# Spreading v by scaled ScalarE copies and normalising rows in two GpSimd instructions in a Macaron block (FFN, linear attention, FFN)

**Profile.** The page is one execution under the profiler, slowest core; times in us unless marked ns, Lnnn a source line. Parts: engine busy times, 40 slices in busy tenths (PEclk is TensorE's granted clock), DMA queues, the critical chain, the costliest instruction groups (busy, mean ns, idle before and its releaser), DMA issues.

```text
span 147.1 us, 4491 instructions
## 1 busy us (share of the span) xinstructions
PE 126.6 (86%) x1895; PEld 102.5 (70%) x1895; DVE 97.2 (66%) x252; ACT 82.8 (56%) x141; POOL 74.5 (51%) x73
## 2 busy tenths in 40 slices
PE   5999999478999939999995399998797996899892
PEld 5989798355598716767983277587565785679791
DVE  4897898685685799048939941895277478329611
ACT  4275662478884753578647066795457692270540
POOL 7442387999528799200299790007970009502400
PEclk9999999999999995699999658999999999999999
DMA  3898003970092000005600000091002000020022
GB/s 101 265 231 185 10 0 143 314 114 4 4 343 91 0 0 4 0 4 191 237 7 4 2 0 4 0 370 62 4 0 71 4 4 0 4 71 0 2 76 71
DMA packets 10652, 11.04 MB, mean 75 GB/s; under 512 B 772, under 2 KB 6920, under 8 KB 10632
## 3 DMA queue, kind: packets, MB, share of 16 engines
q1 hardware_dynamic: 10192, 10.55, 23.6%
q10 hardware_dynamic: 440, 0.20, 0.5%
HBM read 2.36 MB, written 1.05 MB: 23 GB/s over the span
## 4 chain that ended last, share of the span: by engine, by line
POOL 32%; PE 30%; issue 21%; DVE 12%; ACT 2%; POOLq 0%; DVEq 0%
POOL xn L1007 13%; POOL v_blocks L1035 8%; POOL rstd L999 6%; PE wide L332 4%; PE G L306 4%; PE wide L384 3%; POOL x_b L1011 3%; DVE stats L794 3%; POOL x_bout L1011 2%; PE G L315 2%; PE SO L343 2%; PE SO L358 2%; DVE feat L833 2%; PE G L297 2%; ACT expo L646 2%
## 5 line engine op out<-in xcount | busy, mean ns | idle before, releaser
L833 DVE SCALAR_TENSOR_TENSOR feat<-expo,wide 128x1024 f32<-128x1024 f32 x32 | 38.9, 1219 | 30.4 <-ACT expo L646 30.3
L646 ACT ACTIVATE expo<-wide,minus_one 128x1024 f32<-128x1024 f32 x32 | 35.7, 1115 | 16.8 <-PE wide L332 16.8
L999 POOL TENSOR_TENSOR rstd<-var_eps,minus_half 128x4 f32<-128x4 f32 (+1 forms) x15 | 13.6, 907 | 54.3 <-DVE var_eps L805 54.3
L332 PE MATMUL wide<-qk_packed,proj_padded 128*128 128x512 f32 x64 | 24.1, 462 | 3.9 <-DVE feat L833 2.3
L306 PE MATMUL G<-w,hidden 128*128 128x128 f32 x208 | 26.8, 277 | 0.0
L306 PEld LDWEIGHTS G<-w,hidden 128*128 128x128 f32 x208 | 25.4, 191 | 1.1
L629 ACT ACTIVATE hidden<-G,b_cols 128x512 f32<-128x512 f32 (+1 forms) x25 | 16.0, 649 | 9.6 <-PE G L299 9.2
L1007 POOL TENSOR_SCALAR xn<-x,mean,rstd 128x128 f32<-128x128 f32 x24 | 18.7, 794 | 0.6
L1035 POOL TENSOR_TENSOR v_blocks<-v_rows,own_block 128x2176 f32<-128x2176 f32 x4 | 15.6, 3888 | 4.5 <-ACT v_rows L640 4.5
L343 PE MATMUL SO<-feat 128*32 128x32 f32 x1024 | 15.8, 202 | 1.8 <-DVE feat L833 1.7
L297 PE MATMUL G<-xnT_hi,w_hi 128*128 128x512 f32 (+1 forms) x25 | 12.1, 485 | 4.4 <-DVE xnT_lo L820 4.4
(11 more groups left out here) (104 smaller groups left out, 209.1 us busy)
## 6 DMA issues: line engine op xcount, KB each, us to landing
qk_packed<-qk_hi SPq DMA_DIRECT2D x16, 256.0 KB, 2.5
qk_packed<-qk_lo SPq DMA_DIRECT2D x8, 256.0 KB, 2.5
qk_packed<-sixteenth SPq DMA_DIRECT2D x2, 512.0 KB, 6.3
x_in<-in_L_attn_x_dram SPq DMA_DIRECT2D x3, 256.0 KB, 4.6
out_dram<-x SPq DMA_DIRECT2D x3, 256.0 KB, 2.3
w<-in_L_ffn_W_dram SPq DMA_DIRECT2D x2, 256.0 KB, 4.2
x_in<-in_L_attn_x_dram SPq DMA_DIRECT2D x2, 128.0 KB, 2.3
out_dram<-x SPq DMA_DIRECT2D x2, 128.0 KB, 1.8
```

Of the source, the lines that this page charges most:

```text
L332: mm = pe.matmul(wide[n % 2][:, s, tokens(c)], proj_padded[:, s, h, :], qk_packed[:, c % 2, h, tokens(c)], start=True, stop=True)
L646: nc.scalar.activation(expo[:, n % 2, :, tokens(c)], wide[n % 2][:, :, tokens(c)], ACT.Exp, bias=minus_one[:, 0:1]).then_inc(exp_done, 1)
L833: nc.vector.scalar_tensor_tensor(out=feat[:, n % FEAT_BUFS, :, tokens(c)], in0=expo[:, n % 2, :, tokens(c)], scalar=1.0, in1=wide[n % 2][: ...
L999: nc.gpsimd.tensor_tensor(rstd[k][:, part], var_eps[k][:, part], minus_half[:, 0:n], ALU.pow).then_inc(rstd_ready[k], 1)
```

**Old kernel.**

- time, median of 3 runs: 149.37 us (149.12 to 150.77)
- the profiled execution: 149.0 us, of which its span is 147.1 us
- PE busy: 126.6 us (86% of the span), 1895 matmuls
- DVE busy: 97.2 us (66%), 252 instructions
- ACT busy: 82.8 us (56%), 141 instructions
- POOL busy: 74.5 us (51%), 73 instructions
- mean granted clock of TensorE: 0.953

**Computes.**

```
x = x + 0.5 * ffn(layernorm(x))                      # A: W2.T relu(W1.T xn + b1) + b2, inner size 512
x = x + attention(layernorm(x)) @ w_out.T + b_out    # 8 heads of 16; in blocks of 32 rows
x = x + 0.5 * ffn(layernorm(x))                      # B: the same weights as A

layernorm(x) = (x - mean) / sqrt(var + 1e-5)         # no scale, no shift
attention, per head h and block of 32 rows:
  qp = elu(q @ proj[h]) + 1 ; kp = elu(k @ proj[h]) + 1        # 16 -> 128 features
  out = qp @ (kp.T @ v) / (qp @ kp.sum(rows) + 1e-8)
```

**Modification.**

- **v**: `v_rows` and POOL's `spread_v` are gone. ACT writes `v_blocks` straight from PSUM in four scaled copies a chunk, one for each block of 32 rows, with a column of `own_block` as the scale; two of them stand in the fill of step 4 and two in that of step 5. `mix` counts four of them. The columns beside v are written once, ahead of the loop, by one POOL instruction.
- **Normalising on POOL**: instead of four `tensor_scalar` of one tile there are two `tensor_tensor` over all four tiles, with the per-row numbers repeated along the row: subtract the mean, wait for that, multiply by the root. PE waits once for all four tiles.
- **Statistics**: `bn_aggr` on each tile and one addition of eps take the place of the six small instructions.
- **Fills**: FFN A's and FFN B's first products move forward by a step or so (all four of a chunk are in steps 0 to 3), the second products stand in steps 4 and 5 (chunks 0, 1) or 4 to 7 (chunk 2). For chunk 3, the statistics move from step 5 to step 2 of chunk 0 and the turn of its rows from step 0 of chunk 1 to step 5 of chunk 0. FFN A's residual with the statistics behind it moves from step 6 to step 5. The turn of chunk 0's rows for FFN B moves from step 7 to step 6 of chunk 1.
- POOL's queue holds the rest in the same order.

The diff, cut to its core (declarations, the parts of ACT's fills that follow PE's moved products, and renamed arguments are left out):

```diff
-        def normed_before(k, u, on_vector):
-
-            return sum(b - a for v, (_, a, b) in enumerate(SETS[k][:u]) if (v in VECTOR_SETS[k]) == on_vector)
+        def normed_before(k, u):
+
+            return sum(b - a for v, (_, a, b) in enumerate(SETS[k][:u]) if v in VECTOR_SETS[k])
+
+        def normed_on_pool(k, u):
+
+            return sum(1 for v in range(u) if v not in VECTOR_SETS[k])
...
                     if u in VECTOR_SETS[k]:
-                        wait(pe, xn_ready[k], normed_before(k, u, True) + n + 1)
-                    else:
-                        wait(pe, xn_pool[k], normed_before(k, u, False) + n + 1)
+                        wait(pe, xn_ready[k], normed_before(k, u) + n + 1)
+                    elif n == 0:
+                        wait(pe, xn_pool[k], normed_on_pool(k, u) + 1)
                     mm = pe.transpose(bank[:, t * P:(t + 1) * P], xn[k][:, t, :], ident[:, :])
...
                 if h == 0:
-                    wait(pe, v_spread, c + 1)
+                    wait(pe, v_spread, NB * (c + 1))
+                    wait(pe, tails_set, 1)
...
             def fill_before(c, s):
 
-                u = set_of(c + 2)
                 if s == 5 and c < 2:
-                    ffn_down(0, u, 1, GC)
+                    ffn_down(0, set_of(c + 2), 2, GC)
                 if s == 5 and c == 2:
-                    wait(pe, v_ready, c + 2)
-                    ffn_up(1, 0, 3, GA)
+                    ffn_down(1, 0, 1, GC)
                 if s == 5 and c == 3:
                     ffn_down(1, 1, 1, GA)
...
                 if s == 0 and c == 1:
-                    wait(pe, hidden_ready[0], NI * u)
-                    turn_normed(0, u, GB)
+                    ffn_up(0, u, 0, GA)
                 if s == 1 and c == 0:
                     ffn_up(0, u, 1, GA)
                 if s == 1 and c == 1:
                     wait(pe, x1_ready, u)
                     turn_attn(0, GC)
-                    wait(pe, v_ready, 2)
-                    ffn_up(0, u, 0, GA)
-                if s == 2:
-                    if c == 0:
-                        wait(pe, x1_ready, u)
-                    else:
-                        wait(pe, xn_lo[0], u + 1)
+                    ffn_up(0, u, 1, GB)
+                if s == 2 and c == 0:
+                    wait(pe, x1_ready, u)
                     turn_normed(1, u - 1, GB)
+                    wait(pe, hidden_ready[0], NI * u + 2)
+                    ffn_up(0, u, 2, GA)
                 if s == 2 and c == 1:
+                    wait(pe, hidden_ready[0], NI * u + 2)
+                    turn_normed(1, u - 1, GB)
                     out_product(0, GC)
-                    wait(pe, hidden_ready[0], NI * u + 1)
-                    ffn_up(0, u, 1, GA)
+                    ffn_up(0, u, 2, GA)
                 if s == 3:
                     qk_product(u - 1, 0, GB)
-                    if c == 0:
-                        wait(pe, hidden_ready[0], NI * u + 1)
-                    else:
+                    if c == 1:
                         wait(pe, x2_ready, 1)
                     qk_product(u - 1, 1, GC)
-                    wait(pe, hidden_ready[0], NI * u + 2)
-                    ffn_up(0, u, 2, GA)
+                    wait(pe, hidden_ready[0], NI * u + 3)
+                    ffn_up(0, u, 3, GA)
                 if s == 4:
-                    wait(pe, hidden_ready[0], NI * u + 3)
+                    wait(pe, hidden_ready[0], NI * u + 4)
                     v_product(c + 1, GA)
-                    wait(pe, qk_lo_ready, 2 * (c + 1) + 1)
-                    ffn_up(0, u, 3, GB)
                     wait(pe, qk_lo_ready, 2 * (c + 1) + 2)
                     ffn_down(0, u, 0, GC)
+                    ffn_down(0, u, 1, GC)
                 if s == 5:
-                    ffn_down(0, u, 2, GC)
-                if s == 6:
                     ffn_down(0, u, 3, GC)
-                if s == 7 and c == 1:
-                    wait(pe, v_ready, 3)
-                    turn_normed(2, 0, GA)
+                if s == 5 and c == 0:
+                    wait(pe, qk_lo_ready, 4)
+                    turn_normed(0, set_of(3), GB)
+                if s == 6 and c == 1:
+                    turn_normed(2, 0, GB)
...
             def fill_third(s):
 
                 if s == 0:
-                    wait(pe, hidden_ready[0], NI * (set_of(3) + 1))
-                    ffn_up(1, 0, 0, GB)
+                    ffn_up(1, 0, 0, GA)
                 if s == 1:
                     wait(pe, x1_ready, set_of(3) + 1)
                     turn_attn(1, GC)
-                    ffn_up(1, 0, 1, GA)
+                    ffn_up(1, 0, 1, GB)
                 if s == 2:
-                    wait(pe, hidden_ready[1], 1)
+                    wait(pe, hidden_ready[1], 2)
                     turn_normed(1, set_of(3), GB)
                     out_product(1, GC)
+                    ffn_up(1, 0, 2, GA)
                 if s == 3:
                     qk_product(set_of(3), 0, GB)
                     wait(pe, x2_ready, 2)
                     qk_product(set_of(3), 1, GC)
+                    wait(pe, hidden_ready[1], 3)
+                    ffn_up(1, 0, 3, GA)
                 if s == 4:
-                    wait(pe, hidden_ready[1], 2)
+                    wait(pe, hidden_ready[1], 4)
                     v_product(3, GA)
-                    wait(pe, qk_lo_ready, 2 * 3 + 1)
-                    ffn_up(1, 0, 2, GB)
-                if s == 5:
                     wait(pe, qk_lo_ready, 2 * 3 + 2)
                     ffn_down(1, 0, 0, GC)
                 if s == 6:
-                    ffn_down(1, 0, 1, GC)
-                    wait(pe, hidden_ready[1], 3)
+                    ffn_down(1, 0, 2, GC)
                     turn_normed(2, 1, GB)
                 if s == 7:
-                    ffn_down(1, 0, 2, GC)
                     ffn_down(1, 0, 3, GC)
...
-            def v_copy(c, bank):
+            def v_spreading(c, bank, part):
                 wait(act, v_sum, c + 1)
-                wait(act, v_spread, c)
-                nc.scalar.copy(v_rows[:, 0:TILES[c], :, 0:HD].rearrange("p t h d -> p (t h) d"),
-                               bank[:, tokens(c)].rearrange("p (th d) -> p th d", d=HD)).then_inc(v_ready, 1)
+                wait(act, mixed, HEADS * (c - 1))
+                for j in part:
+                    nc.scalar.mul(v_blocks[:, c % 2, 0:TILES[c], :, j, 0:HD].rearrange("p t h d -> p (t h) d"),
+                                  bank[:, tokens(c)].rearrange("p (th d) -> p th d", d=HD),
+                                  own_block[:, j:j + 1]).then_inc(v_spread, 1)
...
                 if s == 4:
-                    v_copy(c + 1, GA)
-                    relu(0, u, 3, GB)
-                if s == 7 and c == 1:
-                    normed_hi(2, 0, GA)
+                    v_spreading(c + 1, GA, range(0, 2))
+                if s == 5:
+                    v_spreading(c + 1, GA, range(2, NB))
+                if s == 5 and c == 0:
+                    normed_hi(0, set_of(3), GB)
+                if s == 6 and c == 1:
+                    normed_hi(2, 0, GB)
...
-            act.wait_ge(rows_set, 2)
-            v_copy(0, SO)
+            act.wait_ge(masks_set, 2)
+            v_spreading(0, SO, range(NB))
...
-                n, base, part = len(tiles), 4 * u, slice(tiles.start, tiles.stop)
+                n, base, part = len(tiles), 3 * u, slice(tiles.start, tiles.stop)
                 wait(dve, turned[k], u - 1 if len(tiles) < NT else u)
                 for t in range(n):
                     bn = nc.vector.bn_stats(stats[k][:, tiles[t], :], src[:, t, :])
                 bn.then_inc(stat_part[k], 1)
-                even, odd = stats[k][:, part, 0:3], stats[k][:, part, 3:6]
                 wait(dve, stat_part[k], base + 1)
-                nc.vector.tensor_tensor(gap[k][:, part], even[:, :, 1], odd[:, :, 1], ALU.subtract)
-                nc.vector.tensor_tensor(both[k][:, part, :], even[:, :, 1:3], odd[:, :, 1:3], ALU.add).then_inc(stat_part[k], 1)
+                for t in tiles:
+                    bn = nc.vector.bn_aggr(moments[k][:, t, :], stats[k][:, t, :])
+                bn.then_inc(stat_part[k], 1)
                 wait(dve, stat_part[k], base + 2)
-                nc.vector.tensor_tensor(gap_sq[k][:, part], gap[k][:, part], gap[k][:, part], ALU.mult)
-                nc.vector.tensor_scalar(mean[k][:, part], both[k][:, part, 0], 0.5, None, ALU.mult)
-                nc.vector.tensor_scalar(spread[k][:, part], both[k][:, part, 1], 1.0 / D, EPS, ALU.mult, ALU.add).then_inc(stat_part[k], 1)
-                wait(dve, stat_part[k], base + 3)
-                nc.vector.scalar_tensor_tensor(out=var_eps[k][:, part], in0=gap_sq[k][:, part], scalar=0.25,
-                                               in1=spread[k][:, part], op0=ALU.mult, op1=ALU.add).then_inc(stat_part[k], 1)
```

(54 more changed lines are left out.)

42 lines of the change are left out of this document (17 added, 25 removed).

**After the run.** The kernel now needs 8.8% less time.

The changed kernel takes **136.59 us** (median of 4 runs, 136.59 to 136.78) against 149.64 for the kernel before (4 runs beside it): ratio 0.912, 95% interval 0.907 to 0.918. Its profiled execution took 136.6 us with a span of 134.8 and a mean granted clock of 0.997; that of before took 149.0 and 147.1. Some executions of a kernel are over 1.5% longer than its fastest, at a lower granted clock; medians here take them in, ratios leave them out.

The account below looks back on a forecast made before the run. TensorE was taken as the bound, idling at two seams behind VectorE statistics held by GpSimd's tensor_tensor, then at half clock. Terms summed to -9.4 us: 149.0 to 139.6, plus 0.4 for the median, 140.0; range 137.0 to 146.0.

Parts of the forecast that it names:

- Ahead of the loop: Before the loop, shorter statistics were to save 0.3 us (plus 0.3 to minus 0.5).
- First seam: Heads 8 to 9, chunk 0 to 1: turn, idle and slow clock gone (6.4 us), new waits back; net minus 5.0.
- half of 6.1 us: Heads 8 to 9: PE's 6.1 us of work at clock 0.50 was to halve, gaining 3.05 us.
- Chunk 1, steps 1 to 4: One more relu in step 2 was to delay scores_copy: plus 0.4 us (0 to 1).
- Second seam and chunk 2: Heads 16 to 17: idle and slow clock gone, net minus 5.1 us; chunk 2, step 6: wait 1.8 for 2.1, minus 0.3.
- The step that failed: Price of each of the two normalising tensor_tensor, taken from x_b: 1.28 us (0.92 to 2.24), with a handover 2.65.
- Chunk 3, step 0: FFN B's first product waits for normed_lo behind feature(25), with one ffn_down between instead of two: plus 0.9 us.
- slower: Normalising tensor_tensor takes 2.24 us, FFN B's turns wait and the clock falls after each: 154.1 us; chance 0.06.
- should nothing new wait: Condition given for a time under 137 us, chance 0.02.
- It doesn't do what it says: The seams stand for another reason and only POOL's time falls: 148 to 150 us; chance 0.04.
- The clock falls at a new place: Chunk 2, step 6: PE's one wait of 1.8 us drops the clock: 142.9, range 142 to 145 us; chance 0.23.
- The lock comes back: Chunk 1, step 5: POOL's new tensor_tensor hold chunk 3's eps addition: 145.4 us, range 143.5 to 147; chance 0.11.

Follow-up runs that it names:

- undo_v: Changed kernel with v taken back to one ScalarE copy and one 3.9 us GpSimd multiplication a chunk: 143.71 us, ratio 0.952.
- bias_later: Kernel before with GpSimd's x + b2/2 of chunk 3 moved behind the rows of chunk 2: 147.44 us, ratio 0.984.
- keep_warm_half: Kernel before with 9 and 18 unread products in PE's idle time around heads 8 to 9 and 16 to 17: 146.04 us, ratio 0.972.
- lock_forms: Changed kernel plus 42 rounds behind its last output, pairing six GpSimd operations with seven small VectorE forms; its total time says nothing.
- slow_rows: Changed kernel with a spare GpSimd instruction (0.51 us) between the two that normalise FFN B's rows: 138.50 us, ratio 0.924.
- lo_early: Changed kernel with VectorE's normed_lo(2, 1) moved from step 7 to step 6 of chunk 2: 136.36 us, ratio 0.912.
- moves_only: Kernel before with only the products and turns in their new slots; v, normalising and statistics as before: 141.43 us, ratio 0.945.

**Why the prediction was wrong, though its mechanism holds.**

**The mechanism holds.** Held statistics and the fall of the clock behind them made the seams: undo_v brings the second one back at its place, with a wait of 2.86 us where some 3 were expected (its slow clock cost far less than expected), bias_later frees the first statistic and halves the wait, keep_warm_half prices the clock by itself. The Trainium skill ("SBUF — State Buffer", section "Who interferes with whom") says of VectorE's side that an instruction with two operands in SBUF, or a `tensor_scalar` in a mode with two ports, contends with GpSimd, and one with a single operand outside such a mode does not; lock_forms agrees under `tensor_tensor` (0.68 to 0.99 us for two of a held form, 0.22 to 0.23 for the same two where nothing holds them and for two `bn_aggr` or `reciprocal`); in which mode its `tensor_scalar` ran, no trace shows. Its condition on GpSimd's side, an instruction that reads SBUF, does not cover what was measured: GpSimd's `tensor_scalar` over columns reads SBUF and leaves VectorE's `tensor_tensor` at 0.22 for two.

**Step by step**, by the milestones, "like for like" with the two moved products put back where they stood:

- *Ahead of the loop* -0.3 forecast, -0.6 measured. Two sets of statistics stand one behind the other on that path, each 0.3 shorter (PE's product behind the first comes at 15.41 instead of 15.70, the first features' products at 26.46 instead of 27.07); the walk counted one.
- *First seam* (mix of head 0 to 10) -5.0 forecast, -4.6 measured, like for like -5.4. The waits forecast (0.9 for score(8), 0.5 behind) are there: 0.78, and 0.34 (a weight load) and 0.19. Its "half of 6.1 us" is too much for the clock taken alone (1.5); clock and hold don't add up as separate terms, since PE at full clock meets the late engine.
- *Chunk 1, steps 1 to 4* (10 to 13) +0.4 and +0.2, like for like +0.1: PE works through there (10.52 of 10.52 us), so the term measured next to nothing.
- *Second seam and chunk 2* (13 to 23) -5.4 together and -6.6, like for like -5.7. **The step that failed stands here**: "x_b is that instruction in shape, at 1.28 ... I take 1.28". x_b repeats a row, the rows of `xn` are combined with a repeated column, which takes 1.04. A pair was 2.16 us (68.52 to 70.68) and not 2.65. The turns wait 0.32 and 0.94 instead of 0.9 and 1.8; slow_rows puts 0.40 of the 0.49 back and gets 0.4 at each back. The rest, 0.2 and 0.5, is my walk of PE's work, and in chunk 2 most of it is no gain: PE waits 0.38 us earlier, for a copy of scores (90.21).
- *Chunk 3, step 0* (23 to 26) +0.9 and +0.45: the wait is 0.95 as walked, but PE then waits less for the residual (0.57, 0.95 before). lo_early shows the two as one slack.
- *Behind it* nothing was forecast, and -1.1 came. The sum has no term for the third turn of FFN B's rows, at step 6 of chunk 3, though the rival "slower" counts it: there -0.6 came, as four tiles in 2.16 us instead of 3.12 end the halting (slow_rows: a wait returns there). The rest lies in smaller waits and after the loop.
- The forecast added 0.4 for the median over the profiled execution; here they are the same.

So the price of the pair enters three times, and once the sum did not count it at all. slow_rows, with most of the price put back, ends 1.2 us later and at 138.50 in the median, inside the predicted range; without that error the time would have fallen into it. The other 1.8 of the 3.0 us between the forecast of 139.6 and the profiled 136.6 are spread over the terms above. A time under 137 had 0.02, "should nothing new wait"; it came although four new waits stand there (0.78, 0.32, 0.94 and 0.95 us).

**The prices.** Scaled copy 0.71 for 0.69; four aggregations and eps 0.6 (70.87 to 71.46) for 0.5; GpSimd's strided instruction 1.09, and nearly hidden: it held the addition of eps for 1.07 us, but PE's first FFN product came only 0.09 us later (8.44 instead of 8.35).

**The rivals.** "It doesn't do what it says" falls with undo_v, "slower" with 1.04. "The clock falls at a new place" did not happen in the changed kernel (1.00 behind 0.94), but it is real: it fell at that very turn in keep_warm_half (0.62) and in moves_only (98.0 to 100.5 us, 0.50), where the rows come tile by tile. "The lock comes back" did not happen either: the second instruction of the pair ends at 70.68, the addition of eps starts at 71.29, 0.6 us later where 0.3 was walked.
